# Cosine attention: a head pair on two column halves, sums of exponentials by a product with ones, one projection per pair

### What does this kernel compute?

```python
def _L1_attn_ref(x, w_qkv, w_out, b_out, logit_scale):
    ...
    qn = q / jnp.maximum(jnp.linalg.norm(q, axis=-1, keepdims=True), EPS)
    kn = k / jnp.maximum(jnp.linalg.norm(k, axis=-1, keepdims=True), EPS)
    scale = jnp.exp(jnp.minimum(logit_scale, MAX_LOG_SCALE))
    cos_dots = jnp.einsum('bhid,bhjd->bhij', qn, kn) * scale
    attn = jax.nn.softmax(cos_dots, axis=-1)
    out = jnp.einsum('bhij,bhjd->bhid', attn, v)
    out = out.transpose(0, 2, 1, 3).reshape(b, n, -1)
    return out @ w_out + b_out
...
x = x + _L0_attn_ref(_layernorm(x, axis=-1), ...)
x = x + _L0_ffn_ref(_layernorm(x, axis=-1), ...)
x = x + _L1_attn_ref(_layernorm(x, axis=-1), ...)
x = x + _L1_ffn_ref(_layernorm(x, axis=-1), ...)
```

### What does the change do?

The values lose their column of ones. The products of a head pair go to the two column halves of one bank, one score tile at a time, between the score products. A second product, with a 128x64 block of ones in place of the values, puts each head's sum of exponentials on the same 64 rows of another bank. VectorE inverts those sums (128x512) and multiplies the product by them; one projection over all 128 rows then serves both heads, and the projections of a batch's eight pairs add up in one bank, opened by a product of zeros, that is added to x once per batch. ScalarE no longer copies the product. Key pieces are turned as they are; their inverse lengths (128x8) go into the scale of the exponential.

```diff
-                def attend(bb, h):
-                    pe.wait_ge(exp_done, 2 * (PAIR_UNITS * bb + TILES * (h // 2 + 1)))
...
-                    head_there(bb, h - 1)
+                def attend(b, p, number, kt):
+
+                    pe.wait_ge(exp_done, 2 * (TILES * number + kt + 1))
+                    if kt == 0:
...
+                        above_zero(pe, outT_ready, number)
+                    for odd in range(2):
+                        last = mm(ps_out[ROWS_OF[odd], :], v[:, kt, 2 * p + odd, :], probs[p % 2][:, kt, odd, :],
+                                  start=(kt == 0), stop=(kt == TILES - 1))
+                    if kt == TILES - 1:
+                        last.then_inc(out_made, 1)
+
+                def sum_up(b, p, number):
+
+                    pe.wait_ge(exp_done, 2 * TILES * (number + 1))
+                    above_zero(pe, rsum_ready, number)
                     for kt in range(TILES):
-                        last = mm(ps_out[0:VC, :], v[:, kt, h, :], probs[h % PROBS][:, kt, :],
-                                  start=(kt == 0), stop=(kt == TILES - 1))
-                    last.then_inc(out_made, 1)
...
-                    above_zero(pe, y_added, seen - 1)
-                    mm(ps_y[:, t % 2, 0:D + 1], outT[h % 2][:, t * P:(t + 1) * P], w_out[:, h, :], start=True, stop=True)\
-                        .then_inc(y_made, 1)
+                        for odd in range(2):
+                            last = mm(ps_sum[ROWS_OF[odd], :], ones[:, :], probs[p % 2][:, kt, odd, :],
+                                      start=(kt == 0), stop=(kt == TILES - 1))
+                    last.then_inc(sum_made, 1)
+
+                def project(b, p, number):
+                    pe.wait_ge(outT_ready, number + 1)
+                    if p == 0:
+                        above_zero(pe, y_added, b)
+
+                        mm(ps_y[:, :].rearrange("p (t d) -> p t d", t=TILES), zeros[:, :],
+                           zeros[:, :].unsqueeze(1).to_broadcast([P, TILES, P]), start=True, stop=False)
+                    for t in range(TILES):
+                        last = mm(ps_y[:, t * D:(t + 1) * D], outT[:, t * P:(t + 1) * P], w_out[:, p, :],
+                                  start=False, stop=(p == PAIRS - 1 and t == TILES - 1))
+                    last.then_inc(projected, 1)
...
                 def step(after, b, bb, old, par):
                     for s in range(STEPS):
...
                         if bb is not None:
                             scores(bb, 1 - par, s, 0)
                         if piece(after, b, s + LEAD):
                             make_piece(after, b, bb, par, s)
-                        if projected:
-                            project(*projected, 0)
+                        if attended:
+                            attend(*attended, kt)
                         if bb is not None:
                             scores(bb, 1 - par, s, 1)
-                        if projected:
-                            project(*projected, 1)
                         if b is not None:
                             turn_piece(after, b, bb, s)
-                        if projected:
-                            project(*projected, 2)
+                        if s % 2 == 0 and pair_of(bb, old, p - 2):
+                            project(*pair_of(bb, old, p - 2))
                         if attended:
-                            attend(attended[0], attended[1])
-                        if projected:
-                            project(*projected, 3)
+                            attend(*attended, kt + 1)
+                        if s % 2 == 0 and attended:
+                            sum_up(*attended)
```

On VectorE, `invert` comes last in an odd step and `normalise_pair` first in the even step after it:

```diff
+                def invert(b, p, number):
+                    dve.wait_ge(sum_made, number + 1)
+                    nc.vector.reciprocal(rsum[:, :], ps_sum[:, :]).then_inc(rsum_ready, 1)
+
+                def normalise_pair(b, p, number):
+                    dve.wait_ge(rsum_ready, number + 1)
                     dve.wait_ge(out_made, number + 1)
...
+                    above_zero(dve, projected, number)
+                    nc.vector.tensor_tensor(outT[:, :], ps_out[:, :], rsum[:, :], ALU.mult).then_inc(outT_ready, 1)
```

More of the change, by code:

```diff
@@ L1342 @@
 VC = CHD + 1
+PAIRS = CHEADS // 2
 STEPS = CHEADS
@@ L1351 @@
 UNIT = 256.0
-PROBS = 4
 PAIR_UNITS = CHEADS // 2 * TILES
+Y_STEP = 3
 ADD_STEP = TILES * TOP_K
@@ L1369, in stage_cosine_attention @@
         w_v = [sb(f"c_w_v{n}", [D, CINNER], F32R) for n in ("_high", "_low")]
-        w_out = sb("c_w_out", [VC, CHEADS, D + 1])
+        w_out = sb("c_w_out", [P, PAIRS, D])
+        ones = sb("c_ones", [P, CHD])
+        zeros = sb("c_zeros", [P, P], BF16)
         b_out = sb("c_b_out", [P, D])
@@ L1392, in stage_cosine_attention @@
         queries = [sb(f"c_queries{i}", [P, PAIR_TILES, SEQ]) for i in range(2)]
[L1394 to L1399, removed]
+        v = sb("c_v", [P, TILES, CHEADS, CHD])
+        probs = [sb(f"c_probs{i}", [P, TILES, 2, SEQ]) for i in range(2)]
+        w_qk_in, w_v_in = probs[0][:, 0:2, :, :].rearrange("p t o k -> p (t o k)"), probs[1][:, 0, :, :].rearrange("p o k -> p (o k)")
+        key_scale = [sb(f"c_key_scale{i}", [P, TILES, CHEADS]) for i in range(2)]
+        rsum = sb("c_rsum", [P, SEQ])
+        outT = sb("c_outT", [P, SEQ])
         places_now = sb("c_places_now", [P, TILES * TOP_K], U32)
@@ L1407, in stage_cosine_attention @@
         ps_front = ps("c_ps_front", [P, 512])
-        ps_y = ps("c_ps_y", [P, 2, 512])
+        ps_sum = ps("c_ps_sum", [P, 512])
+        ps_y = ps("c_ps_y", [P, 512])
         ln = LayerNorm(mem, "c_ln")
@@ L1421, in stage_cosine_attention @@
         out_made, outT_ready = sem("c_out_made"), sem("c_outT_ready")
-        act_outT_ready = sem("c_act_outT_ready")
-        y_made, rsum_ready, y_added = sem("c_y_made"), sem("c_rsum_ready"), sem("c_y_added")
+        sum_made, rsum_ready = sem("c_sum_made"), sem("c_rsum_ready")
+        projected, y_added = sem("c_projected"), sem("c_y_added")
         places_ready, gates_ready, gathered = sem("c_places_ready"), sem("c_gates_ready"), sem("c_gathered")
@@ L1427, in stage_cosine_attention @@
         loads = [(w_qk_in, w["qkv"][:, 0:2 * CINNER]), (w_v_in, w["qkv"][:, 2 * CINNER:]),
-                 (w_out[:, :, :], w["out"]), (b_out[:, :], w["b_out"].partition_broadcast(P)),
+                 *((w_out[odd * CHD:(odd + 1) * CHD, :, :],
+                    w["out"].rearrange("c (p o) d -> o c p d", o=2)[odd][0:CHD, :, 0:D]) for odd in range(2)), (b_out[:, :], w["b_out"].partition_broadcast(P)),
                  (log_scale[:, :], w["log_scale"].partition_broadcast(P))]
@@ L1472, in piece, with pair_of @@
             return None if b is None else (b, i, QK_TILES * b + i)
-        def head(back, old, h):
-            b, h = (back, h) if h >= 0 else (old, h + CHEADS)
-            return None if b is None else (b, h, CHEADS * b + h)
+        def pair_of(back, old, p):
+            b, p = (back, p) if p >= 0 else (old, p + PAIRS)
+            return None if b is None else (b, p, PAIRS * b + p)
         with nc.Block() as block:
@@ L1488, in _ @@
                 nc.gpsimd.memset(power[:, :], -0.5).then_inc(set_up, 1)
-                nc.gpsimd.memset(v[:, :, :, CHD:VC], 1.0).then_inc(set_up, 1)
+                nc.gpsimd.memset(ones[:, :], 1.0).then_inc(set_up, 1)
+                nc.gpsimd.memset(zeros[:, :], 0.0).then_inc(set_up, 1)
                 ln.set_up(nc, pool)
-                pool.wait_ge(set_up, 2)
+                pool.wait_ge(set_up, 3)
                 def take_places(b):
@@ L1551, in step @@
                     for s in range(STEPS):
-                        done, summed = head(bb, old, s - 3), piece(after, b, s + 1)
+                        summed, p = piece(after, b, s + 1), s // 2
+                        if s % 2 == 0 and pair_of(bb, old, p - 2):
+                            normalise_pair(*pair_of(bb, old, p - 2))
                         if summed:
@@ L1555, in step @@
                         if b is not None:
[L1556 to L1564, removed]
+                            unit_length(b, par, s)
+                        if s % 2 and pair_of(bb, old, p - 1):
+                            invert(*pair_of(bb, old, p - 1))
+                        if s == Y_STEP and old is not None:
+                            add_y(old)
                         if after is not None and ADD_STEP <= s < ADD_STEP + TOP_K:
@@ L1620, in square_sum, with unit_length @@
                         .then_inc(limited_ready, 1)
-                def unit_length(b, i):
+                def unit_length(b, par, i):
+                    t, g = i // QK_BANKS, i % QK_BANKS
                     dve.wait_ge(inverse_ready, QK_TILES * b + i + 1)
-                    rows = raw[i % RAWS][:, :].rearrange("p (h d) -> p h d", d=CHD)
-                    nc.vector.tensor_tensor(rows, rows, inverse[i % 2][:, :].unsqueeze(2).to_broadcast([P, BANK_HEADS, CHD]),
```

(57 more changed lines are left out.)

### Where does the old version spend its time?

One profiled execution on the slowest core, in us unless ns is written; L12 is line 12 of the kernel. 1 busy time (PEld: TensorE's weight loads), 2 busy tenths in 40 slices (PEclk: granted clock), 3 DMA queues, 4 the chain that ended last, 5 costly groups with the idle time before them and its releaser, 6 DMA issues. The chain is left out here.

```text
span 4913.8 us, 75310 instructions
## 1 busy us (share of the span) xinstructions
PE 4369.9 (89%) x24904; PEld 2719.5 (55%) x24904; DVE 2793.8 (57%) x6227; ACT 2332.0 (47%) x3640; POOL 1668.3 (34%) x1340
## 2 busy tenths in 40 slices
PE   4887888868994999999999999999996888869999
PEld 2444444447992444444444444444442777759998
DVE  4555555553214444444444444444435999969998
ACT  1444444566662555555555555555552322225554
POOL 1000000036206444333433334433311455534444
PEclk8999999999995999999999999999997999989999
DMA  3111111232221000000000000000002000000000
GB/s 68 29 28 29 30 30 28 41 129 93 92 73 30 4 5 5 6 5 6 5 5 4 5 5 4 6 5 5 1 1 60 0 0 0 0 20 8 8 8 8
DMA packets 86519, 109.16 MB, mean 22 GB/s; under 512 B 14510, under 2 KB 58542, under 8 KB 85550
## 3 DMA queue, kind: packets, MB, share of 16 engines
q1 hardware_dynamic: 78016, 88.36, 7.5%
q0 software_dynamic: 8192, 16.79, 1.2%
HBM read 41.14 MB, written 37.75 MB: 16 GB/s over the span
## 5 line engine op out<-in xcount | busy, mean ns | idle before, releaser
L1750 PE MATMUL c_ps_out<-c_probs,c_v 128*65 128x512 f32 x2048 | 922.8, 593 | 0.0
L1676 ACT ACTIVATE c_probs<-c_ps_scores,c_shift,c_unit_scale 128x512 f32<-128x512 f32 x1024 | 741.2, 774 | 226.8 <-PE c_ps_scores L1738 212.4
L1634 DVE RECIPROCAL c_rsum<-c_ps_y 128x1 f32<-128x1 f32 x1024 | 171.4, 167 | 1005.4 <-PE c_ps_y L1770 994.1
L1531 POOL TENSOR_TENSOR c_square<-c_raw 128x512 f32<-128x512 f32 x256 | 277.0, 1082 | 1097.4 <-ACT c_raw L1689 1095.5
L443 DVE TENSOR_REDUCE a_neg_max<-a_ps_max 128x1 f32<-128x384 f32 (+3 forms) x704 | 429.6, 638 | 309.4 <-PE a_ps_max L571 305.4
L1738 PE MATMUL c_ps_scores<-c_queries,c_keys 64*128 64x512 f32 x2048 | 579.0, 642 | 3.1 <-issue 3.1
L1770 PEld LDWEIGHTS c_ps_y<-c_w_out,c_outT 65*128 65x128 f32 x2048 | 344.7, 190 | 369.7 <-issue 182.3
L1750 PEld LDWEIGHTS c_ps_out<-c_probs,c_v 128*65 128x65 f32 x2048 | 274.8, 138 | 450.1 <-issue 450.1
L1770 PE MATMUL c_ps_y<-c_w_out,c_outT 65*128 65x129 f32 x2048 | 424.0, 289 | 4.7 <-DVE c_outT L1646 3.0
L1538 POOL TENSOR_TENSOR c_inverse<-c_norm,c_power 128x8 f32<-128x8 f32 x256 | 423.7, 1655 | 4.3 <-DVE c_norm L1619 4.3
L504 ACT ACTIVATE a_probs<-a_ps_st 128x768 f32<-128x768 f32 x256 | 207.4, 810 | 435.8 <-PE a_ps_st L584 434.0
(11 more groups left out here) (269 smaller groups left out, 8551.0 us busy)
## 6 DMA issues: line engine op xcount, KB each, us to landing
a_heads_q<-a_parts_q SPq DMA_DIRECT2D x192, 64.0 KB
a_heads_k<-a_parts_k SPq DMA_DIRECT2D x192, 64.0 KB
b_sorted_rows<-b_nothing SPq DMA_DIRECT2D x46, 256.0 KB, 3.0
b_w_in<-b_sorted_rows SPq DMA_DIRECT2D x46, 256.0 KB, 2.8
routed_given<-b_w_in SPq DMA_DIRECT2D x46, 256.0 KB
out_dram<-x_rows SPq DMA_DIRECT2D x64, 64.0 KB, 1.5
b_w_in<-in_w_W SPq DMA_DIRECT2D x1, 2048.0 KB, 9.8
b_w<-in_w_W SPq DMA_DIRECT2D x8, 256.0 KB
```

Of the source, the lines that this page charges most:

```text
L1531: nc.gpsimd.tensor_tensor(square[i % 2][:, :], raw[i % RAWS][:, :], raw[i % RAWS][:, :], ALU.mult).then_inc(square_ready, 1)
L1676: nc.scalar.activation(probs[h % PROBS][:, kt, :], ps_scores[:, 2 * half + odd, :], ACT.Exp, bias=shift[:, h:h + 1], scale=unit_scale[:, h ...
L1750: last = mm(ps_out[0:VC, :], v[:, kt, h, :], probs[h % PROBS][:, kt, :], start=(kt == 0), stop=(kt == TILES - 1))
```

### How fast was the old version?

| | before |
|---|---|
| median of three runs | 4,917.09 us |
| profiled execution | 4,915.88 us, span 4,913.8 us |
| granted TensorE clock, mean | 0.966 |
| TensorE busy | 4,369.9 us (89%), 24,904 instructions |
| VectorE busy | 2,793.8 us (57%), 6,227 instructions |
| ScalarE busy | 2,332.0 us (47%), 3,640 instructions |
| GpSimd busy | 1,668.3 us (34%), 1,340 instructions |

### Faster or slower?

Change in run time: +0.68%.

The changed kernel took 4,951.47 us (median of four runs, 4,947.21 to 4,957.68) against 4,917.23 us for the kernel before in the same comparison: a ratio of 1.0068, 95% interval 1.0051 to 1.0086. It is slower by 34 us, where a gain of 117 us was forecast.

A forecast was written before the change was run, and what follows sets the result against it. TensorE was taken to bound the cosine stage: 1.6 us a pair saved on projections, less 0.7 us for added changes between kinds of product, net 0.9 us for 128 pairs, 115 us. Forecast 4,800 us, range 4,735 to 4,875.

The forecast's parts named there:

- the length of TensorE's queue of work for a pair: Cosine stage: TensorE bounds it, other engines leave slack, so its queue for one head pair (two steps of 8.5 us) counts.
- ScalarE set aside as not the limit: Cosine stage: ScalarE loses its share of the copies and was not the limit; no time was counted for it.
- 0.7 us a pair for the added borders: TensorE, value product cut in four between other matmuls: leaving row halves costs about 0.2 us; 0.7 us a pair taken.
- 1.6 us a pair: TensorE's projections: four over 128 rows, some 0.9 us by estimate, replace eight over 65 at 2.5 us a pair.
- the case in which they run one after the other: Value products' two column halves run serially: 6.9 us more a pair, 880 us, about 5,680 us; slower overall had 0.07.
- values and sums together cost about as much as the old product: TensorE, per pair: values 3.44 us plus sums by ones 3.44 us, again 6.9 us, if column halves overlap.
- The reciprocal of 128x512: VectorE, once per pair: even at several us it should fit beside 16 us of TensorE, its result wanted one step later.

### Why was the prediction wrong?

**The main cause of the 34 us is a new wait on ScalarE, 0.53 us a head pair, 68 us in all.** TensorE's pieces, turned pieces and value projections share one bank. Before, the product of probabilities and values stood between turning a piece and projecting values, and its 3.44 us hid ScalarE's copy of the turned piece. The kernel before, in an odd step:

```profile
2615.65 0.66 PE L1813 MATMUL c_ps_front<-ident,c_raw 128*128 128x128 f32 x4 [0.23 <-DVE c_raw L1625]
...
2616.39 0.59 ACT L1664 ACTIVATE c_queries<-c_ps_front 128x512 f32<-128x512 f32 x1
2616.45 3.60 PE L1750 MATMUL c_ps_out<-c_probs,c_v 128*65 128x512 f32 x8
...
2620.03 0.48 PE L1727 MATMUL c_ps_front<-c_w_v_high,c_xnT_high 128*128 128x512 f32 x1
```

The copy ends at 2,616.98 and the value projection starts at 2,620.03, with no wait. After, only one score tile's product of 1.01 us stands there in the odd steps, and ScalarE still runs two exponentials (1.45 us) before the copy. With nothing but the copy moved ahead of those exponentials the kernel took 4,883.16 us, 68 us less than the changed kernel and 0.7% below the kernel before. So without this wait the change is a gain.

**The step that failed** is the first one of the prediction, that what counts is the length of TensorE's queue of work for a pair, with ScalarE set aside as not the limit. It put TensorE's wait for ScalarE at nothing; that wait is 68 of the 151 us between the forecast gain of 117 and the measured loss of 34. ScalarE's load indeed fell, by 77 us over the whole run, and it idles for long stretches. But the order of its work sets when the shared bank comes free, and the prediction moved the long product without asking which wait it had covered.

**The changes between kinds of product were mis-sized.** TensorE passes from one kind of product to another, between the full array, row halves and column halves, 8 times in a pair before the change and 13 times after it. The prediction allowed 0.7 us a pair for the added borders. In the trace, per pair, the four value products and the sums take 7.50 us without the wait (3.96 and 3.54) instead of 6.87, the pieces 0.21 us more, and the turned pieces 0.19 us more: 1.03 us. That is about 0.2 us for each of the five. Two runs show that borders have such a price. With the projection put between the value product and the sums, two borders more per pair and the same work, the kernel took 38.5 us longer than the changed kernel, 0.30 us a pair; with the two value products of a step side by side, two borders fewer, and the copies early enough, it took 4,836.92 us, 46 us below the run in which only ScalarE's copy was moved, and the time of the value products fell from 3.96 to 3.64 us a pair. Both give 0.15 to 0.18 us a border. The Trainium skill, "TensorEngine Tiling (Array Packing)", in the part Key Properties, says that different tiles can run in parallel and that changing the tiling mode drains TensorE. The traces agree with the first: 1.01 us for four instructions that take 1.72 in a row. They agree with the second in that each change of kind costs time, those 0.15 to 0.18 us, but they do not show a drain as the reason. They do show one thing more: between 2,400 and 2,800 us of the changed kernel the first weight load behind a border starts with its matmul (0.001 to 0.003 us ahead in the median), while without a border it starts 0.11 us ahead (from turned piece to projection) or 0.43 us ahead (from value product to sums). No run tells whether that lost lead or a drain is the price.

**The projections were worth a little less.** Four over 128 rows in place of eight over 65 were to save 1.6 us a pair; they took 1.01 instead of 2.37 us, 1.36 us less.

**The loop's end was not thought of.** The loop runs two batches per pass, and at its end TensorE idles for 3.02 us where it idled for 0.60 before, and then runs at a lower granted clock for a while, where it stayed at 1.00 before. The two batches around such an end take together about 4.7 us more than two batches outside the loop, before about 2.0: some 2.6 us per 16 pairs, 0.17 us a pair. Moving ScalarE's copy left it in place (2.87 us idle). The windows of the changed kernel around one such end show it (us from and to, length, TensorE busy, granted clock, share of the DMA engines, GB/s), and above them the timeline row of the first product of the new pass:

```profile
2558.65 1.13 PE L1743 MATMUL c_ps_scores<-c_queries,c_keys 64*128 64x512 f32 x4 [3.02 <-issue]
```

```profile
2555.63:2558.65 3.02, 0.00 (x1) 1.00 0.13 30
2558.65:2560.36 1.71, 1.71 (x6) 0.94 0.05 14
2560.36:2563.90 3.54, 3.54 (x10) 0.55 0.00 0
2564.00:2566.00 2.00, 2.00 (x16) 1.00 0.00 0
```

After the idle stretch the granted clock falls from 1.00 to a mean of 0.55, which is nearly all at the lower level of 1.2 GHz, and is back at 1.00 by 2,564 us.

**The sum, put right**, per pair: 1.36 us saved on the projections, 1.03 lost at borders, 0.53 lost to the wait, and some 0.2 at the loop's end make 0.4 us more, and the trace has 0.42 (17.11 to 17.53). Over 128 pairs that would be 53 us, but it holds for batches of the loop: the second batch, outside it, took 137.67 instead of 135.89 us, 0.22 us more a pair. From the first score product of the stage to the first of its last batch the difference is 43.5 us (2,080.3 against 2,036.8); the stretch of the stage ahead of this is 4.2 us shorter than before and the one behind it 10.6 us, which leaves 29 us in the stage.

**What held.** The two column halves do run together, so the 880 us of the case in which they run one after the other did not come, and values and sums together cost about as much as the old product apart from the borders. The reciprocal of 128x512 took 3.36 us, and no TensorE wait in the steady steps ended with it. With the wait gone and the value products joined the kernel came to 4,836.92 us, 80 us below the kernel before where 117 were forecast, so most of the gain is in the change, under another order of work.

### What carries over to other kernels?

Before a long operation is cut up or moved, list the waits that end while it runs: here 3.44 us of product had hidden a copy on an engine that was less than half busy, and the copy cost 0.53 us a pair as soon as 1.01 us was left to hide it. Products in column halves run together, but keep them side by side: every border with a full-array product or one in row halves cost 0.15 to 0.2 us here. Where an engine in order serves a shared bank, put the copy that frees the bank ahead of work that nobody waits for yet.

### What did the runs show of the hardware that was not expected?

The reciprocal on VectorE is far from the pace of other operations of the same shape: 3,357 ns for 128x512 from a PSUM bank, against 690 ns for the multiplication of a bank of that shape (`c_outT`, L1650).

The time from the start of the last value product of a loop pass to the first scores of the next one differs little whatever fills it, at the same end in each run: 5.12 us before the change, 5.51 after it, 4.84 with ScalarE's copy moved ahead of the exponentials, 5.32 with the value products of a step joined, and 5.70 with the projection put between product and sums, while the idle part is 0.60, 3.02, 2.87, 2.49 and 3.21 us. That fits a turnaround of about 5 us which only work already handed to TensorE can cover, so that a shorter last product lays it bare. The packets in the traces point the same way: at all 25 loop ends with a new pass behind them, in the five kernels, a 16 KB packet of the queue that the profile's page lists as `q8 instruction` starts 2.6 to 3.2 us ahead of the first scores of that pass. Before the change this packet starts 1.9 us ahead of the start of TensorE's last matmul of the pass, and part of the stretch is covered; in the changed kernel it starts 0.5 to 0.9 us behind that start, and TensorE has next to nothing left. No run was made to test this, and that TensorE waits for this packet stays an inference.
